# A gated 3x3 convolution in fp16 halves: tanh output moved to PSUM, one accumulator instead of two, image rows kept by parity

## What was changed

- The tanh output `t` moves from SBUF (two buffers) to PSUM (one buffer). `acc` goes from two blocks to one, and the drain releases it half by half.
- `xn` holds the image by row parity, with the channel halves inside a row. The gate is one instruction of 1024 elements instead of two of 512.
- GpSimd no longer makes `xcl`; VectorE does (`x_low`). GpSimd's windows are flat pieces of 1056 elements.
- The small convolution goes in four blocks of nine slots (each two matmuls) in steps 0, 2, 4, 6 instead of six slots in each of steps 0 to 5, and in front of the output matmuls of its step. Several of the side operations move to other steps. Group mean and variance use `yp` instead of `acc`.
- The weights W are staged in a tile of their own and in `osb` instead of in `xn`.

```diff
-DRAIN_AT = 4
-STATS_AT = 8
-ROWS_HIGH_AT = (7, 8, 9, 11)
+DRAIN_AT = 3
+NORMALISE_AT = 2
+STATS_AT, DEV_AT = 5, 16
+ROWS_HIGH_AT = (7, 9, 11, 15)
-M12_AT, HIDDEN_AT, TAP_BIAS_AT = 10, 13, 14
+M12_AT, HIDDEN_AT, TAP_BIAS_AT = 10, 14, 15
-X_HIGH_AT = 15
-ROW_SUMS_AT, TAP_PRODUCTS_AT = 7, 10
+X_HIGH_AT, X_LOW_AT = 16, 17
+CONV_AT = (0, 2, 4, 6)
+ROW_SUMS_AT, CHANNEL_AT, TAP_PRODUCTS_AT = 8, 9, 11
+MEAN_AT, VAR_AT = 12, 14
...
-        xn = sb("xn", [P, PAIRS, H, SR, SC])
+        xn = sb("xn", [P, 2, HR, H, SC])
...
-        t = sb("t", [P, 2, H, N])
-        u = sb("u", [P, 2, H, N])
+        u = sb("u", [P, 2, H * N])
...
-        acc = ps("acc", [P, 2, 2, N])
+        acc = ps("acc", [P, 2, N])
         sc = ps("sc", [P, H, N])
+        t = ps("t", [P, BR, H, COLS])
...
-            def split_inside(p, q):
-
-                pool.wait_ge(xch_done, p + 1)
-                nc.gpsimd.tensor_tensor(xcl[:], inside(q), xch[:], ALU.subtract).then_inc(xcl_done, 1)
...
             def tanh(g, l):
                 for h in range(H):
                     act.wait_ge(s_done, 2 * g + h + 1)
 
-                    act.wait_ge(u_done, 2 * (g - 2) + h + 1 + U0)
-                    nc.scalar.activation(t[:, l % 2, h, :], sc[:, h, :], ACT.Tanh,
+                    act.wait_ge(u_done, g + U0)
+                    nc.scalar.activation(t[:, :, h, :], sc[:, h, :].rearrange("p (r c) -> p r c", c=COLS), ACT.Tanh,
                                          bias=tbias[:, h:h + 1]).then_inc(t_done, 1)
...
+            def x_low(p, q):
+                dve.wait_ge(xch_done, p + 1)
+                for b in range(2):
+                    ins = nc.vector.tensor_tensor(centre(xcl, b), inside(q, b), centre(xch, b), ALU.subtract)
+                ins.then_inc(xcl_done, 1)
...
-                for h in range(H):
-                    dve.wait_ge(t_done, 2 * g + h + 1)
-                    nc.vector.scalar_tensor_tensor(
-                        out=u[:, l % 2, h, :].rearrange("p (r c) -> p r c", c=COLS),
-                        in0=t[:, l % 2, h, :].rearrange("p (r c) -> p r c", c=COLS), scalar=1.0,
-                        in1=xn[:, q, h, b + dy:b + dy + PR - 1:2, dx:dx + COLS],
-                        op0=ALU.add, op1=ALU.mult).then_inc(u_done, 1)
+                dve.wait_ge(t_done, 2 * g + 2)
+                nc.vector.scalar_tensor_tensor(
+                    out=u[:, l % 2].rearrange("p (r c) -> p r c", c=COLS),
+                    in0=t[:].rearrange("p r h c -> p (r h) c"), scalar=1.0,
+                    in1=rows_of(q, b + dy)[:, :, :, dx:dx + COLS].rearrange("p r h c -> p (r h) c"),
+                    op0=ALU.add, op1=ALU.mult).then_inc(u_done, 1)
...
+                    if m == 0:
+                        dve.wait_ge(summed, 2 * p + b + 1)
+                    else:
+                        dve.wait_ge(used, TAPS * (2 * p + b + 1) + USED0)
...
-                if k == 0:
-
-                    pe.wait_ge(drained, 2 * (n - 1) + DR0)
-                for h in range(H):
-                    for m in range(H):
-                        cols = slice(m * P, (m + 1) * P)
+                for m in range(H):
+                    if k == 0:
+
+                        pe.wait_ge(drained, 2 * (n - 1) + m + 1 + DR0)
+                    cols = slice(m * P, (m + 1) * P)
+                    for h in range(H):
...
-                        outputs(g, l, 2 * p + e // TAPS)
                         if not final:
                             if e == 0:
 
                                 pe.wait_ge(dsb_done, p + 1)
-                            conv_slots(p + 1, (q + 1) % PAIRS, e * CONV_SLOTS, CONV_SLOTS)
+                            if e in CONV_AT:
+                                count = len(slots) // len(CONV_AT)
+                                conv_slots(p + 1, (q + 1) % PAIRS, CONV_AT.index(e) * count, count,
+                                           i + 1 if q == 2 and not last else None)
...
+                        outputs(g, l, 2 * p + e // TAPS)
```

More of the change, by code:

```diff
@@ L68, in build @@
     PR = 2 * BR
-    SR, SC = PR + 2, COLS + 2
+    SC = COLS + 2
+    HR = R // 2 + 1
+    ROW = H * SC
+    FLAT = BR * ROW
     STEPS = 2 * TAPS
@@ L90, in build @@
         xraw = sb("xraw", [P, H, R * COLS])
-        xn = sb("xn", [P, PAIRS, H, SR, SC])
[L92 to L96, removed]
+        xn = sb("xn", [P, 2, HR, H, SC])
+        xt = sb("xt", [P, XT_SLOTS, FLAT])
+        xth = sb("xth", [P, 2, WIN, BR, H, SC], F16)
+        xtl = sb("xtl", [P, 2, WIN, BR, H, SC], F16)
+        xch = sb("xch", [P, 2, BR, H, COLS], F16)
+        xcl = sb("xcl", [P, 2, BR, H, COLS], F16)
+        wstage = sb("wstage", [P, H * TAPS * C - 2 * H * N])
         wh = sb("wh", [P, H, TAPS, C], F16)
@@ L112, in build @@
         wmax = sb("wmax", [P, 3])
+        wpart = sb("wpart", [P, 2])
         wmaxall = sb("wmaxall", [P, 3])
@@ L157, in build @@
         g02 = spare2[:, WIN * nR:WIN * nR + nR]
-        wf_out = xn[:, 2:4].rearrange("p q h r c -> p (q h r c)")[:, 0:nW]
-        wf = [wraw, wf_c1, wf_out]
-        ws = [wcomb, wf_c1, wf_out]
+        nS = nW - 2 * H * N
+        osb_flat = osb[:].rearrange("p h n -> p (h n)")
+        wf_out = [(slice(0, nS), wstage[:]), (slice(nS, nW), osb_flat)]
+        ws = [[(slice(0, WIN * nR), wcomb)], [(slice(0, nC), wf_c1)], wf_out]
         w_hi = [wdh[:].rearrange("p w h k m -> p (w h k m)"), wch[:].rearrange("p h m -> p (h m)"),
@@ L209, in build, with flat, rows_of @@
         used = sem("used")
+        summed = sem("summed")
         drained = sem("drained")
         stored = sem("stored")
-        U0, HI0, LO0, USED0, DR0, ST0 = 4, 2, 2, 4, 4, 16
+        U0, HI0, LO0, USED0, DR0, ST0 = 2, 2, 2, 4, 4, 16
         block = ctx.enter_context(nc.Block())
-        def pairs_of(q):
-            return (1 if q == 0 else 0), (SR - 1 if q == PAIRS - 1 else SR)
+        def flat(a):
+            return a.rearrange("p r h c -> p (r h c)")
+        def rows_of(q, r):
+            return xn[:, r % 2, q * BR + r // 2:q * BR + r // 2 + BR]
         @block.sync
@@ L226, in _ @@
             sp.sem_inc(stored, ST0)
-            sp.dma_start(wf[0], w_d1.rearrange("p h k m -> p (h k m)")).then_inc(w_loaded[0], 16)
-            sp.dma_start(wf[1], w_c1.rearrange("p h m -> p (h m)")).then_inc(w_loaded[1], 16)
+            sp.dma_start(wraw, w_d1.rearrange("p h k m -> p (h k m)")).then_inc(w_loaded[0], 16)
+            sp.dma_start(wf_c1, w_c1.rearrange("p h m -> p (h m)")).then_inc(w_loaded[1], 16)
             def load_image(image):
@@ L239, in _ @@
             sp.dma_start(rmix[:], row_mix).then_inc(c_loaded, 16)
-            sp.dma_start(wf[2], w_out.rearrange("p h k m -> p (h k m)")).then_inc(w_loaded[2], 16)
+            for cols, stage in wf_out:
+                sp.dma_start(stage, w_out.rearrange("p h k m -> p (h k m)")[:, cols]).then_inc(w_loaded[2], 16)
+            sp.wait_ge(wlo_done, 3)
             sp.dma_start(osb[:], x_v[0, 0]).then_inc(res_loaded, 16)
@@ L262, in _, with row_window, row_window_low, inside @@
             sp.wait_ge(stored, 16 * B * PAIRS + ST0)
-        def row_window(eng, q, c):
+        def row_window(eng, q, c, part):
             first, second, op = ((0, 2, ALU.subtract), (1, 2, ALU.add), (2, 1, ALU.subtract),
                                  (3, 1, ALU.subtract))[WINDOWS[c]]
[L268 to L274, removed]
-            w = WINDOWS[c]
[L276 to L280, removed]
+            return eng.tensor_tensor(xt[:, c % XT_SLOTS, part], flat(rows_of(q, first))[:, part],
+                                     flat(rows_of(q, second))[:, part], op)
+        def row_window_low(eng, q, c, part):
+            w = WINDOWS[c]
+            return eng.tensor_tensor(flat(xtl[:, q % 2, w])[:, part], xt[:, c % XT_SLOTS, part],
+                                     flat(xth[:, q % 2, w])[:, part], ALU.subtract)
+        WHOLE = slice(0, FLAT)
+        PARTS = (WHOLE,)
+        def inside(q, b):
+            return rows_of(q, 1 + b)[:, :, :, 1:1 + COLS].rearrange("p r h c -> p (r h) c")
+        def centre(a, b):
+            return a[:, b].rearrange("p r h c -> p (r h) c")
         @block.gpsimd
@@ L285, in _ @@
             nc.gpsimd.memset(ghalf[:], -0.5)
-            nc.gpsimd.memset(xn[:, 0:2], 0.0).then_inc(zeroed, 1)
+            nc.gpsimd.memset(xn[:], 0.0).then_inc(zeroed, 1)
             def tensor_max(n):
@@ L300, in split_rows, with window @@
                 pool.wait_ge(xn_done, p + 1)
+                def window(c):
+                    for part in PARTS:
+                        ins = row_window(nc.gpsimd, q, c, part)
+                    ins.then_inc(xt_done, 1)
                 def low_part(c):
@@ L304, in low_part @@
                     pool.wait_ge(xth_done, WIN * p + c + 1)
[L305 to L314, removed]
+                    for part in PARTS:
+                        ins = row_window_low(nc.gpsimd, q, c, part)
+                    ins.then_inc(xtl_done, 1)
```

(151 more changed lines are left out.)

29 lines of the change are left out of this document (14 added, 15 removed).

## The computation

```python
x1 = _gn(x)
yc = relu(einsum('bnhw,mn->bmhw', x1, w_c1) + b_c1)          # 64 channels
c  = einsum('bmhw,nm->bnhw', yc, w_c2) + b_c2                # 256 channels
yd = relu(_conv3x3(x1, w_d1, b_d1))                          # 64 channels
d  = einsum('bmhw,km->bkhw', yd, w_d2) + b_d2                # 9 taps
attn = 1.0 + tanh(d[:, None, :, :, :] + c[:, :, None, :, :])
out  = x + einsum('bnkhw,onk->bohw', patches(x1) * attn, W)
```

## Baseline

| what | value |
|---|---|
| time, median of 3 | 2452.51 us |
| span of the profiled execution | 2446.0 us |
| TensorE (PE) busy | 2292.6 us, 94% |
| VectorE (DVE) busy | 2299.0 us, 94% |
| ScalarE (ACT) busy | 1594.6 us, 65% |
| GpSimd (POOL) busy | 848.5 us, 35% |
| mean granted TensorE clock | 0.987 |
| first matmul into `acc` | at 88.2 us |

### Profiler output for the unedited kernel

How to read it: one execution, slowest core, us unless ns; L and a number is a source line. 1 busy time by engine, 2 the same in 40 slices (tenths; PEclk the granted TensorE clock), 3 DMA queues, 4 the chain that set the end, 5 groups by cost and what they waited for, 6 DMA issues and landing times. The chain is left out here.

```text
span 2446.0 us, 34610 instructions
## 1 busy us (share of the span) xinstructions
PE 2292.6 (94%) x11104; PEld 957.2 (39%) x11104; DVE 2299.0 (94%) x2307; ACT 1594.6 (65%) x2084; POOL 848.5 (35%) x297
## 2 busy tenths in 40 slices
PE   2799999999999999999999999999999989999999
PEld 1233344434444344343444334343343434444444
DVE  7799999999999999999999999999999999999976
ACT  2576666666666676656677657676566666666765
POOL 1723434323434324443333442324333433333200
PEclk9899999999999999999999999999999999999999
DMA  3020001200012100121001200012010110100011
GB/s 151 1 94 11 35 35 36 104 3 33 35 36 104 35 1 35 36 104 35 23 14 36 104 35 35 2 36 104 35 35 23 59 59 35 35 35 17 19 35 52
DMA packets 27616, 107.19 MB, mean 44 GB/s; under 512 B 1808, under 2 KB 2320, under 8 KB 27280
## 3 DMA queue, kind: packets, MB, share of 16 engines
q1 hardware_dynamic: 27120, 104.60, 11.6%
q10 hardware_dynamic: 288, 0.07, 0.0%
HBM read 71.11 MB, written 33.55 MB: 43 GB/s over the span
## 5 line engine op out<-in xcount | busy, mean ns | idle before, releaser
L587 DVE SCALAR_TENSOR_TENSOR u<-t,xn 128x512 f32<-128x512 f32 x1152 | 1074.5, 973 | 96.8 <-DVE ul L595 63.3
L371 ACT ACTIVATE uh<-u 128x1024 f16<-128x1024 f32 x576 | 609.7, 1058 | 567.3 <-DVE u L587 566.5
L595 DVE TENSOR_TENSOR ul<-u,uh 128x1024 f16<-128x1024 f32 x576 | 906.1, 1573 | 7.3 <-ACT uh L371 2.4
L747 PE MATMUL acc<-uh,wh 128*128 128x512 f16 x2304 | 879.1, 382 | 5.4 <-DVE ul L595 3.0
L747 PE MATMUL acc<-ul,wh 128*128 128x512 f16 x2304 | 879.0, 382 | 0.0
L747 PE MATMUL acc<-uh,wl 128*128 128x512 f16 x2304 | 878.1, 381 | 0.0
L364 ACT ACTIVATE t<-sc,tbias 128x512 f32<-128x512 f32 x1152 | 729.7, 684 | 215.2 <-PE sc L732 146.2
L268 POOL TENSOR_TENSOR xt<-xn 128x1056 f32<-128x1056 f32 x124 | 362.9, 2947 | 413.8 <-DVE xn L552 404.8
L276 POOL TENSOR_TENSOR xtl<-xt,xth 128x1056 f16<-128x1056 f32 x124 | 326.5, 2633 | 477.8 <-ACT xth L375 477.8
L732 PE MATMUL sc<-dpart,dsel 128*128 128x512 bf16 x1024 | 322.2, 386 | 41.5 <-ACT t L364 36.2
L747 PEld LDWEIGHTS acc<-ul,wh 128*128 128x128 f16 x2304 | 226.7, 98 | 287.4 <-issue 27.5
(11 more groups left out here) (71 smaller groups left out, 805.5 us busy)
## 6 DMA issues: line engine op xcount, KB each, us to landing
xraw<-in_x_dram SPq DMA_DIRECT2D x32, 1024.0 KB, 8.9
osb<-in_x_dram SPq DMA_DIRECT2D x32, 1024.0 KB, 5.2
out_dram<-osb SPq DMA_DIRECT2D x32, 1024.0 KB, 4.0
xn<-in_w_out_dram SPq DMA_DIRECT2D x1, 2304.0 KB, 16.6
t<-in_w_d_dram SPq DMA_DIRECT2D x1, 576.0 KB, 3.6
y<-in_delta_dram SPq DMA_DIRECT2D x1, 512.0 KB, 12.5
ws<-in_w_s_dram SPq DMA_DIRECT2D x1, 256.0 KB, 13.0
gavg<-in_group_avg_dram ACTq DMA_DIRECT2D x1, 64.0 KB, 3.5
```

Source lines behind the costliest of these rows:

```text
L371: nc.scalar.activation(uh[:, l % 4, :, :], u[:, l % 2, :, :], ACT.Copy).then_inc(hi_done, 1)
L587: nc.vector.scalar_tensor_tensor(out=u[:, l % 2, h, :].rearrange("p (r c) -> p r c", c=COLS), in0=t[:, l % 2, h, :].rearrange("p (r c) -> ...
L595: nc.vector.tensor_tensor(ul[:, l % 4, :, :], u[:, l % 2, :, :], uh[:, l % 4, :, :], ALU.subtract).then_inc(lo_done, 1)
L747: ins = nc.tensor.matmul(acc[:, b, m, :], w[:, h, k, cols], v[:, l % 4, h, :], start=(k == 0 and h == 0 and j == 0), stop=(k == TAPS - 1 a ...
```

## A guess before measuring

The prediction took VectorE to set the pace, with at least 85 us of gaps on TensorE. Its terms, -331 + 77 + 65 + 130 + 100 = +41 us, gave 2495 us, range 2375 to 2585.

## Timing with the edit

The edit cost 1.4% of the run time.

The changed kernel takes 2486.93 us (median of 4 runs, 2485.39 to 2490.19) against 2451.49 us for the kernel before: a ratio of 1.0145, 95% interval 1.0131 to 1.0159. It is slower by 35 us.

What follows compares the result with a forecast made beforehand.

Steps and rivals of the forecast that it cites:

- VectorE sets the pace of the kernel before, so time taken off VectorE comes off the end (331 us): VectorE's gates: reading tanh from PSUM they run unheld, 1.3 us a step, taking 331 us off the pace-setting engine.
- The 1.95 us a step for the gates: VectorE: average time of a step's two gates before the change, against 1.29 us when GpSimd is quiet.
- Operations on VectorE for `xcl`, 77 us: VectorE takes over x_low: two operations like a low, 2.4 us for each of 32 pieces, 77 us added.
- GpSimd pieces that held gates will hold lows instead, 65 us: VectorE's lows: GpSimd pieces delay them instead of the gates, about 2 us a piece, 65 us added.
- With one tanh buffer ScalarE's side work is exposed, the relu operations by 2.5 us a piece, 130 us in all: ScalarE: tanh and gate alternate strictly, exposing some 2.5 us of relu operations and about 1.5 of splits; 130 us added.
- What the splits exposed: ScalarE's splits, side work no longer hidden with one tanh buffer: about 1.5 us, within the 130 us.
- One accumulator costs 3 us a piece, 100 us: TensorE can't start a block before VectorE drains the last; uneven half pieces no longer average out: 100 us added.
- 331 us of gain: VectorE's gates no longer held by GpSimd pieces: 331 us expected off VectorE.
- 372 us of costs: The four added terms together: x_low 77, held lows 65, exposed ScalarE side work 130, single accumulator 100 us.

## Afterwards

### Why the prediction was right, and where its reasons were not

The forecast was slower, 2495 us (2375 to 2585); measured were 2486.93 us against 2451.49 us before.

**The main cause.** TensorE waits in every piece for the relu outputs `y` in front of the tap products, because the change put the relu operations one step later in ScalarE's order: 66 us in 31 pieces, against 22 us in the steps of the kernel before. Behind 23 of these 31 pauses it runs a while at its lower clock. Moving the relu operations back by that one step, with the rest of the change in place, took the time from 2486.9 to 2416.2 us, which is below the kernel before; moving them a step later in the kernel before took that one from 2450.1 to 2500.9 us. The change lost by this, and not by its layout. (The tap products moved too, from behind the output matmuls of step 10 to the front of those of step 11; in TensorE's order that is only two score matmuls later.) The kernel before with its relu operations a step earlier wasn't run, so what it would gain from shorter waits for `y` isn't known.

Point by point:

- *VectorE sets the pace of the kernel before, so time taken off VectorE comes off the end (331 us).* This is the step that failed. VectorE's busy time did fall, by 370 us, but TensorE set the pace: in the steps of the kernel before it was busy for 2267 of 2352 us and VectorE for 2237, and TensorE waited 3.0 us in all for a low. With visible gaps of 85 us on TensorE, no saving on VectorE could bring much more than that; this number stood beside the sum, and the sum ignored it. (The 1.95 us a step for the gates adds two halves that overlap; their busy time is 1.87 us a step, and the 331 us follow from that.) The mechanism of the saving is shown, for half of the gates' saving: gates that read the tanh from PSUM took 704.0 us, against 885.4 us with the tanh put back into SBUF and all else as changed. That is 181 us; the rest of the gates' fall from 1074.5 us came with the other edits. But with the tanh in SBUF the kernel was 8 us faster, and 30 us faster once the wait for `y` was out of the way.
- *Operations on VectorE for `xcl`, 77 us.* They take 79.8 us, of an engine that has 506 us of waits in front of its gates.
- *GpSimd pieces that held gates will hold lows instead, 65 us.* Wrong in sign: the lows went from 906 to 822 us, and with the tanh put back into SBUF they took 836 us, so freeing the gates put no time on the lows as a whole. GpSimd's busy time fell from 848.5 to 655.9 us; with the tanh back in SBUF it was 781.3 us, so 125 of the 193 us belong to the tanh's place in PSUM, and the rest came with the other edits, among them that GpSimd no longer makes `xcl`. What counts is which low is held: the one in front of the drain of a piece's second block (2.63 us with the tanh in PSUM, 1.22 with it in SBUF) delays TensorE.
- *With one tanh buffer ScalarE's side work is exposed, the relu operations by 2.5 us a piece, 130 us in all.* The size of the relu part was right: TensorE's wait for `y` outside the start is 66 us in 31 pieces, 2.1 us each. The reason was wrong: it is the step at which the relu operations stand in ScalarE's order, and not the single tanh buffer, as TensorE waited 118.6 us for `y` when they were moved a step later in the kernel before, with its two buffers. The lower clock after the pauses, some 30 us, was not in the sum. What the splits exposed isn't seen apart.
- *One accumulator costs 3 us a piece, 100 us.* TensorE waits 57 us for drains, 1.8 us a piece. Draining one step earlier removed that wait and gained 16 us alone, and lost 13 us when the relu operations had been moved as well. What a second accumulator would give wasn't tried. In the change the tanh took the room in PSUM that the second accumulator had; with the tanh back in SBUF that room is free, so such a run was open, and without it the price of the single accumulator stays an estimate.

So the total came out close by luck, because gain and costs were both far too large: 331 us of gain that was hardly there, and 372 us of costs of which some 140 us are seen (45 us more wait for `y`, 57 for drains, 30 of clock, 8 at the start). Beside them the change closed gaps of TensorE: its waits in the steps for tanh in front of the scores fell from 31 to 3 us, and for the statistics from 22 us to none. That leaves 90 us, and the kernel lost 35; the other 55 us aren't accounted for. The small convolutions in four blocks a piece instead of six may be part of it, as matmuls of 0.38 us that start 0.22 us apart hide short pauses; no run tests it.

The Trainium skill, SBUF — State Buffer, section "Who interferes with whom", says that a VectorE instruction with at most one SBUF input outside its faster modes does not contend with GpSimd, and that "Issue order, not op shape, decides who blocks." The traces agree with the first: 1222 ns for the gate with the tanh in PSUM and 1537 ns with it in SBUF. One place behind a normalisation fits the second: with the tanh in SBUF the gate began at 1247.37 us, the GpSimd pieces at 1247.62, and the pieces took 11.12 us; with it in PSUM they began at 1261.75, the low at 1262.63, and the low was held while the pieces took 8.17 us.

### What to carry to other kernels

Before summing what an engine saves, look at the gaps of the engine next to it: when TensorE has 85 us of gaps, 370 us off VectorE are worth little more than that. TensorE took its matmuls in order here: it stood still for 2.16 us with matmuls behind the waiting one that needed nothing of it. So the producer of what such an instruction needs should come early enough; one step of a schedule constant was worth 71 us here, twice the whole effect of the change. (Putting the waiting instruction behind the work that doesn't need it is the other way, which wasn't tried.) And freeing one instruction of a shared resource can hand it to another: ask which instruction is held next, and whether a waiting engine stands behind it.

### What was not expected of the hardware

A pause of about 2.2 us was followed by a fall of TensorE's granted clock in 23 of 31 pieces: time at half clock went from 64 to 124 us of the span, and back to 72 us when the pauses were taken out. And where GpSimd no longer held VectorE's gates, the gates no longer held GpSimd: its 124 pieces that make `xt` took 2855 ns on average beside gates that read the tanh from PSUM, and 3650 ns with the tanh put back into SBUF. With the relu operations a step earlier, the kernel in which GpSimd was held was the faster one, by 30 us.
